# GpSimd makes the youngest chain's products in sixteen slots instead of eight

### Which function is being tuned?

```python
Z = logits / tau                       # 4x4 per token
def step(carry, _):
    u, v = carry
    u = -logsumexp(Z + v[..., None, :], axis=-1)
    v = -logsumexp(Z + u[..., :, None], axis=-2)
    return ((u, v), None)
(u, v), _ = lax.scan(step, (u0, v0), None, length=50)
H_res = exp(Z + u[..., :, None] + v[..., None, :])
...
x = x + (einsum('btij,btjc->btic', H_res, x_streams) + y_distributed)
```

### Which lines change?

GpSimd makes the products of the youngest chain alive in each slot in which at least two chains are alive: chain 1 in slots 8 to 11, chain 2 in 12 to 15, chain 3 in 16 to 23. Before it was chain 2 in 12 to 15 and chain 3 in 16 to 19. The place where ScalarE writes the Exp's result follows.

```diff
 def on_pool(slot, c, m):
-    return (12 <= slot < 20 and c == slot // 4 - 1
-            and (4 <= m <= 52 or 55 <= m < 103))
+    alive = [n for n in range(NCHAIN) if 0 <= slot - 4 * n - 4 < 12]
+    return (c in alive[-1:] and len(alive) > 1 and (4 <= m <= 52 or 55 <= m < 103))
 
 
 def uv_bank(slot, c):
-    if slot < NGRP:
-        return (1, 6, None, None)[c]
-    if c == 3 and slot < 20 or c == 2 and slot == NGRP:
+    if on_pool(slot, c, 4) or c == 2 and slot == NGRP:
         return None
-    return (None, 3, 2, 3)[c]
+    return (1, 6, 7, None)[c] if slot < NGRP else (None, 3, 2, 3)[c]
```

### What did one profiled run look like?

One profiled execution on the slowest core, in us unless ns is written; L12 is line 12 of the kernel. 1 busy time (PEld: TensorE's weight loads), 2 busy tenths in 40 slices (PEclk: granted clock), 3 DMA queues, 4 the chain that ended last, 5 costly groups with the idle time before them and its releaser, 6 DMA issues.

```text
span 696.6 us, 14500 instructions
## 1 busy us (share of the span) xinstructions
PE 504.5 (72%) x5004; PEld 349.1 (50%) x5004; DVE 462.6 (66%) x1156; ACT 327.5 (47%) x1120; POOL 241.1 (35%) x275
## 2 busy tenths in 40 slices
PE   3669558687697755774551676577878889989996
PEld 3558446566575544553431443344544555556553
DVE  5201214477768878888897288898898898983332
ACT  0041314366665667667767245555454544431110
POOL 0110364612432330333434622444623134434330
PEclk9898759967967778867855597788879799999999
DMA  8998767876956476441190126368678789999997
GB/s 259 369 384 282 219 194 226 286 239 205 292 177 172 152 246 199 122 134 28 53 340 4 62 91 241 115 219 279 242 268 290 250 302 338 369 409 393 398 402 290
DMA packets 91932, 166.16 MB, mean 239 GB/s; under 512 B 12277, under 2 KB 62210, under 8 KB 90770
## 3 DMA queue, kind: packets, MB, share of 16 engines
q1 hardware_dynamic: 86706, 146.67, 61.2%
q0 software_dynamic: 3872, 9.80, 4.2%
q10 hardware_dynamic: 1280, 8.75, 3.1%
HBM read 124.62 MB, written 44.76 MB: 243 GB/s over the span
## 4 chain that ended last, share of the span: by engine, by line
DVE 41%; PE 16%; SPq 13%; ACT 12%; issue 8%; POOL 5%; DMA 4%; DVEq 0%; POOLq 0%; ACTq 0%
DVE zone L1087 14%; DVE zone L1094 11%; SPq L310 7%; DVE xt L1246 7%; ACT zone L788 5%; PE ps L646 4%; ACT ps L792 4%; DMA cbuf<-tab_t 3%; POOL zone L1313 2%; PE ps L654 2%; SPq L372 2%; DVE prob L1017 2%; PE ps L565 2%; PE ps L489 2%; PE ps L555 2%
## 5 line engine op out<-in xcount | busy, mean ns | idle before, releaser
L788 ACT ACTIVATE zone<-zone 128x64 f32<-128x64 f32 x396 | 99.2, 250 | 171.1 <-DVE zone L1094 170.4
L646 PE MATMUL ps<-cbuf 128*64 128x256 f32 x1024 | 144.2, 426 | 39.5 <-ACT cbuf L902 17.2
L1094 DVE TENSOR_REDUCE zone<-zone 128x64 f32<-128x256 f32 x388 | 151.7, 415 | 24.3 <-POOL zone L1313 18.5
L1087 DVE TENSOR_TENSOR zone<-zone,ps 128x256 f32<-128x256 f32 x314 | 126.4, 417 | 46.3 <-ACT ps L792 45.7
L646 PEld LDWEIGHTS ps<-cbuf 128*64 128x64 f32 x1024 | 76.1, 151 | 94.2 <-issue 49.5
L1246 DVE TENSOR_TENSOR xt<-xt,ps 128x512 f32<-128x512 f32 x128 | 85.3, 680 | 44.4 <-PE ps L654 42.4
L1400 POOL TENSOR_TENSOR ubuf<-d_all,u_all 128x512 f32<-128x512 f32 x64 | 66.6, 1060 | 63.4 <-PE ps L624 53.5
L509 PE MATMUL ps<-xt,bt 128*32 128x128 f32 x2048 | 79.3, 319 | 12.0 <-DMA bt<-in_bx 10.8
L509 PEld LDWEIGHTS ps<-xt,bt 128*32 128x32 f32 x2048 | 67.9, 149 | 19.1 <-DMA bt<-in_bx 11.5
L792 ACT ACTIVATE ps<-zone 128x64 f32<-128x64 f32 x318 | 72.4, 228 | 10.0
L1305 POOL TENSOR_TENSOR prob<-prob,con 128x512 f32<-128x512 f32 x16 | 20.3, 1270 | 163.2 <-ACT prob L772 163.2
(11 more groups left out here) (130 smaller groups left out, 617.8 us busy)
## 6 DMA issues: line engine op xcount, KB each, us to landing
xt<-in_x SPq DMA_DIRECT2D x32, 1024.0 KB, 6.1
xt<-in_xrow SPq DMA_DIRECT2D x32, 1024.0 KB, 8.2
out<-xt SPq DMA_DIRECT2D x32, 1024.0 KB, 6.1
bt<-in_bx SPq DMA_DIRECT2D x256, 64.0 KB
cbuf<-tab_t SPq DMA_DIRECT2D x128, 128.0 KB, 4.3
zone<-in_b2g ACTq DMA_DIRECT2D x2, 2048.0 KB, 8.2
cbuf<-in_a2c ACTq DMA_DIRECT2D x4, 1024.0 KB, 23.7
tab_t<-av SPq DMA_DIRECT2D x8, 512.0 KB
```

The costliest lines, as they stand in the source:

```text
L646: pe.matmul(ps[64 * q:64 * q + 64, 4 + j, h * HD:(h + 1) * HD], ut[:, u, j, n * P + 64 * q:n * P + 64 * q + 64], t2[:, u, 2 * j + q, :], s ...
L788: act.activation((lrow if row else lcol)[c], small[c], ACT.Ln).then_inc(k_ln[c], 1)
L1087: dve.tensor_tensor(t4(c), (kr if row else kc)[c] .rearrange("p (t i j) -> p t i j", i=4, j=4), bc(uv_at(c, n - 1).rearrange("p (t j) -> p ...
L1094: dve.tensor_reduce(s4(c), t4(c), AX, ALU.add).then_inc(k_sum[c], 1)
```

### What were the times without the change?

| | |
|---|---|
| median of 3 runs | 698.91 us |
| profiled execution, its own time | 698.44 us |
| its span | 696.6 us |
| VectorE busy | 462.6 us (66%) |
| ScalarE busy | 327.5 us (47%) |
| GpSimd busy | 241.1 us (35%) |
| TensorE busy (matmul) | 504.5 us (72%) |
| product on VectorE, operand in PSUM (L1087) | x314, mean 417 ns |
| product on GpSimd (L1313) | x62, mean 643 ns |
| row sum on VectorE (L1094) | x388, mean 415 ns |
| mean granted TensorE clock, share of full | 0.827 |

### What was predicted before the run?

The prediction took the youngest chain's loop through GpSimd, 18.4 us a slot, as the floor where the change acts. About -6 us in slots 8 to 11 and +3 us in slots 20 to 23 gave net -3 us: 696 us, range 685 to 709.

### What happened to the run time?

The edit hardly moved the run time (+0.41%).

The kernel with the change takes 703.55 us (median of 20 runs) against 699.54 us (20 runs of the kernel before, timed together): a ratio of 1.0041, 95% interval 1.0021 to 1.0061. It is slower by about 3 us by this ratio (4 us between the two medians), small but clear of the noise. One of the 20 runs, at 752.2 us, was slow, with a granted TensorE clock of 0.625, and is left out of the ratio. The profiled executions took 704.68 us (span 702.9 us) and 698.44 us (span 696.6 us).

The account below looks back on a forecast made before the run.

Parts of the forecast that it names:

- The loop: Youngest chain's Sinkhorn loop through GpSimd: 1.82 us from product to product, so a slot of 10.1 ticks takes at least 18.4 us.
- Slots 8 to 11, -6 us: Chain 1's products on GpSimd: 18.4 us plus 3 us of other work, 21.5 us a slot against 23.4; about -6 us.
- Slots 20 to 23, +3 us: Chain 3's products on GpSimd: 18.4 us plus some 2.3 us, 20.7 us a slot against 20.0; slot 23 loses most; about +3 us.
- Later slots only shift: Slots behind slot 23: bound by DMA and TensorE, so they only shift in time.
- The way in which it could end slower: Slots 20 to 23: chain 3 stalls behind spreads awaiting TensorE, +12 us, no early gain, 711 us; slower by over 1%: 0.26.

### Why was the prediction wrong?

It forecast 696 us, 3 us less than before, as the balance of a gain of 6 us in slots 8 to 11 and a loss of 3 us in slots 20 to 23. The kernel took 703.55 us, 3 to 4 us more; its range of 685 to 709 us held that, but the balance had the wrong sign. The main cause of the measured outcome is slot 23, which grew from 14.5 to 19.0 us: with that slot's ten products alone on GpSimd the kernel took 1.0061 times the time before (1.0030 to 1.0093), and with every added slot but that one 0.9998 times (0.9964 to 1.0032). Slots are cut here where VectorE starts its first score subtraction (slots 0 to 15) or its first add (from slot 16 on).

- **The loop.** The prediction took the youngest chain's loop through GpSimd as the floor of a slot, 1.82 us a tick. This was right, and 1.75 us was the floor: 22 of the 30 distances between GpSimd's products in slots 8 to 11 lie between 1.75 and 1.95 us. When GpSimd's product was cut to half its pairs, 0.41 us in place of 0.64 us, the floor fell to 1.52 us and the added slots became 9.6 us shorter, with VectorE's work unchanged.
- **Slots 8 to 11, -6 us: this step failed.** It was the floor of 18.4 us a slot plus an estimate of 3 us for the mask, the gathers and VectorE's other work, 21.5 us (the terms add up to 21.4). The slots take 23.0 us on average (92.1 us), only 1.0 us less than before in total. The 30 distances sum to 68.3 us (216.03 to 284.28), 15.8 us over thirty at the floor. That is 5.3 us for ten ticks, so the estimate of 3 us was too small: a slot has one or two distances of 2.8 to 3.7 us and one of 4.8 to 4.9 us, in which the product stands behind the mask, the mask's wait for ScalarE, and a gather. GpSimd's timeline of the kernel after, one such stretch:

```profile
250.81 0.64 POOL L1311 TENSOR_TENSOR zone<-zone 128x256 f32<-128x256 f32 x1 [1.11 <-ACT zone L790]
253.20 1.28 POOL L1303 TENSOR_TENSOR prob<-prob,con 128x512 f32<-128x512 f32 x1 [1.75 <-ACT prob L770]
254.62 0.97 POOL L1263 DMA_INDIRECT m_g<-tab_m,idx  x1
255.60 0.65 POOL L1311 TENSOR_TENSOR zone<-zone 128x256 f32<-128x256 f32 x1
```

  ScalarE had written the operand of the last of them by 252.60 (an Exp from 252.34, 0.26 us). VectorE's 10.5 us of saved work turned into 15.1 us of waiting for GpSimd's products. Even the 1.0 us isn't a gain of the moved products: with GpSimd given the same load and all products left on VectorE, the four slots took 91.6 us, and some 1.5 us of slot 8 goes with a single VectorE subtraction (last section).
- **Slots 20 to 23, +3 us: the right mechanism, too small a size; this step failed too.** Slots 20 to 22 took 0.4 us more and slot 23 4.5 us. The 0.4 us can't be put down to chain 3's products: with those left on VectorE and only slots 8 to 11 changed, slots 20 to 22 took the same 65.0 us. The prediction said that slot 23, with chain 3 alone, loses most, and its floor of 18.4 us was near the 19.0 us measured; but it took slots 21 to 23 at their mean, 20.0 us, and so held 20.7 us for each against a base that hid a slot of 14.5 us. The slot has ten products. The nine distances between them take 13.1 us on VectorE (1.46 us each) and 16.8 us on GpSimd: 2.6 us of the difference is the longer loop, 9 by 0.29 us, and 1.0 us is the last distance, 2.77 us, in which the product stands behind a spread (1.04 us) and a gather (0.97 us). The start adds 0.6 us, as the first product waits behind a spread that waits for chain 2's end, and what follows the last product 0.2 us. With VectorE's products at a granted TensorE clock of 0.80, as in the kernel with only slots 8 to 11 changed, the slot took 16.0 us, and the difference was 3.0 us.
- **"Later slots only shift": not quite.** Slot 24 took 15.4 to 15.5 us in the three kernels in which GpSimd made slot 23's products, and 14.6 us in the five other profiles. There the first product that VectorE takes back reads its vector from SBUF, where ScalarE had put it for GpSimd, and it took 1.24 us beside two spreads on GpSimd, where the products with the vector in PSUM take 0.42 us:

```profile
582.12 2.07 POOL L1398 TENSOR_TENSOR ubuf<-d_all,u_all 128x512 f32<-128x512 f32 x2
583.24 1.24 DVE L1085 TENSOR_TENSOR zone<-zone 128x256 f32<-128x256 f32 x1
```

  The whole stage behind slot 23 took 120.4 us, and 122.5 us with slot 23 alone moved, against 116.6 to 118.9 us in the six other profiles. In both, TensorE waited 2 to 3 us in slot 27 for the table rows from DMA and its granted clock was 0.82 to 0.91 in slots 27 and 28, where it was 1.00 before. That a late slot 23 brings this on is not shown: with all but slot 23 moved, slot 26 took 17.1 us at a granted clock of 0.90, where it took 15.6 us at 1.00 before.
- **The way in which it could end slower** was told as stalls of chain 3 behind the spreads in GpSimd's queue, at 2.3 us a tick in slots 20 to 23, 711 us. Such stalls are there, but small: 1.6 of the 4.5 us in slot 23, and slots 20 to 22 kept their pace. That GpSimd's products delay the work behind them isn't the cause either: the load of GpSimd's queue without the longer loop gave 0.9970 (0.9937 to 1.0003) of the time before, and only 1.6 us more in slots 20 to 22.

The Trainium skill, GPSIMD Engine Reference, section 3.1, has VectorE 1.96 times as fast as GpSimd in an add of 2048 numbers a partition; here, at 256 numbers and with one operand in PSUM for VectorE, the product took 645 ns on GpSimd and 416 ns on VectorE, a factor of 1.55. What mattered is not the factor but the 0.29 us that a tick becomes longer, in a loop that nothing else hides.

### What carries over to other kernels?

Moving one step of a dependent loop to an idle engine frees the busy one only if the loop isn't the limit; compare the loop's length through either engine, read off between two starts in the trace, with what the stage takes, slot by slot and not as a mean over slots with different limits. A chain that runs alone should take the shortest loop, however idle the other engine is. In a queue that runs in order a product also pays for the work, and the waits, of what stands ahead of it.

### What was not expected of the hardware?

One VectorE subtraction with both operands in SBUF took 2.39 us in slot 8 of the kernel before, in a stretch where GpSimd ran back to back; from the timeline of that kernel, both engines:

```profile
209.92 0.94 POOL L1265 DMA_INDIRECT lg_g<-tab_lg,idx  x1 [0.30 <-issue]
...
210.41 2.39 DVE L1116 TENSOR_TENSOR zone<-zone 128x256 f32<-128x256 f32 x1
210.88 1.06 POOL L1274 TENSOR_TENSOR mbd<-m_g,con 128x512 f32<-128x512 f32 x1
211.89 0.61 POOL L1285 TENSOR_TENSOR cbd<-c_g,con 128x256 f32<-128x256 f32 x1
212.47 0.64 POOL L1296 TENSOR_TENSOR lbd<-lg_g,con 128x160 f32<-128x160 f32 x1
```

With the change the same subtraction took 0.42 us (at 210.85). There GpSimd's next instruction behind the gather (210.36 to 211.31) was a product that waited for its operand until 216.03, so the three spreads behind it came after the subtraction. The same holds in all five profiles in which GpSimd made chain 1's products in slots 8 to 11, or products from constants in their places: 0.42 us, and slot 8 took 23.3 us with half a product and 24.2 to 24.4 us in the others. In the three without, it was 2.39 us and 25.9 us. So about 1.5 us of what slots 8 to 11 seem to gain goes with where this one instruction falls. The Trainium skill, SBUF — State Buffer, section "Who interferes with whom", says that a VectorE instruction with two SBUF inputs contends with a GpSimd instruction that reads SBUF, and that whichever is issued second blocks. In slot 24 of the kernel after, the trace agrees: VectorE's product of 1.24 us started at 583.24, while GpSimd was in its two spreads (582.12 to 584.19), and ended 0.29 us behind them. In slot 8 it agrees only in that the two collide: the subtraction started 0.47 us ahead of the first of the three spreads, and it was the subtraction that took long, through two of them. Why is not shown. The Sinkhorn product with its vector in PSUM kept its 416 ns beside GpSimd's 645 ns.
